# Second cross attention: value units between the score steps of a pair

**Profiler page.** One profiled execution on the slowest core, in us unless ns is written; L12 is line 12 of the kernel. 1 busy time (PEld: TensorE's weight loads), 2 busy tenths in 40 slices (PEclk: granted clock), 3 DMA queues, 4 the chain that ended last, 5 costly groups with the idle time before them and its releaser, 6 DMA issues.

```text
span 923.3 us, 19966 instructions; the slowest of 8 cores (912.3 to 923.3 us)
## 1 busy us (share of the span) xinstructions
PE 831.3 (90%) x8282; PEld 570.6 (62%) x8314; DVE 650.8 (70%) x987; ACT 545.2 (59%) x912; POOL 510.0 (55%) x413
## 2 busy tenths in 40 slices
PE   4788899999898988668997999999999999989998
PEld 2356444444444444568566778786868696968657
DVE  3985589899888882697456676777677777775332
ACT  1432566667676767893146858676767686762222
POOL 3676646767777675237100767585858584952000
PEclk9987788889999999677999999999999999999869
DMA  8999334232322402322610000000000000330000
GB/s 278 265 251 281 98 77 103 60 66 46 64 47 50 116 24 104 110 74 104 187 64 19 2 19 1 20 1 19 1 20 2 19 2 2 113 139 1 1 1 8
DMA packets 30890, 65.99 MB, mean 71 GB/s; under 512 B 4378, under 2 KB 20172, under 8 KB 27725
## 3 DMA queue, kind: packets, MB, share of 16 engines
q1 hardware_dynamic: 30800, 64.72, 25.3%
HBM read 53.67 MB, written 11.04 MB: 70 GB/s over the span
## 4 chain that ended last, share of the span: by engine, by line
PE 67%; DVE 22%; issue 4%; ACT 3%; DMA 3%; POOL 2%; SPq 0%; DVEq 0%; ACTq 0%; POOLq 0%
PE score_bank L1516 8%; PE score_bank L1521 6%; DVE WA L2164 6%; PE turn_bank L1579 6%; PE proj_bank L1344 5%; PE score_bank L1301 5%; PE proj_bank L1521 4%; PE turn_bank L1328 4%; PE score_bank L1567 2%; PE proj_bank L1516 2%; DVE RK L1931 2%; PE turn_bank L1323 2%; PE score_bank L1220 2%; DVE nm L1946 2%; PE proj_bank L1328 1%
## 5 line engine op out<-in xcount | busy, mean ns | idle before, releaser
L870 POOL TENSOR_TENSOR RV<-RV,RS 128x960 f32<-128x960 f32 x72 | 154.7, 2148 | 8.3
L861 POOL TENSOR_TENSOR RS<-RS 128x960 f32<-128x960 f32 (+1 forms) x31 | 57.9, 1879 | 137.2 <-ACT RS L1094 137.2
L772 POOL TENSOR_TENSOR RK<-RK 128x256 f32<-128x256 f32 (+1 forms) x141 | 96.8, 687 | 11.1
L1102 ACT ACTIVATE RS<-RS 128x960 f32<-128x960 f32 x96 | 90.4, 960 | 9.8 <-DVE RS L2140 8.1
L1931 DVE CUSTOM_DVE_ANT_0 RK<-score_bank,RS 128x1024 bf16<-128x1024 f32 x64 | 77.9, 1217 | 20.6 <-PE score_bank L1301 20.1
L1301 PE MATMUL score_bank<-RS,PT 96*128 96x512 bf16 x256 | 83.1, 408 | 7.7 <-DVE mpart L1931 7.6
L1931 DVE CUSTOM_DVE_ANT_0 OA<-score_bank,RS 128x1024 bf16<-128x1024 f32 x64 | 77.6, 1213 | 13.8 <-PE score_bank L1301 13.8
L1146 ACT ACTIVATE RS<-score_bank 128x960 f32<-128x960 f32 x64 | 62.2, 972 | 42.3 <-DVE WA L2164 26.5
L970 ACT ACTIVATE RK<-turn_bank 128x512 f32<-128x512 f32 x112 | 65.5, 598 | 26.0 <-PE turn_bank L1328 25.9
L1328 PE MATMUL turn_bank<-PT,RS 128*128 128x256 bf16 x352 | 71.3, 286 | 4.5 <-issue 2.6
L2140 DVE TENSOR_TENSOR RS<-RS,turn_bank 128x960 f32<-128x960 f32 x65 | 73.2, 1146 | 2.9 <-ACT RS L1094 2.9
(11 more groups left out here) (349 smaller groups left out, 1924.3 us busy)
## 6 DMA issues: line engine op xcount, KB each, us to landing
RX<-ctx_dram SPq DMA_DIRECT2D x16, 512.0 KB, 6.2
RS<-key_parts SPq DMA_DIRECT2D x16, 384.0 KB, 5.5
RX<-ctxT_dram SPq DMA_DIRECT2D x4, 1024.0 KB, 13.3
RS<-mask_dram SPq DMA_DIRECT2D x4, 1024.0 KB, 14.4
RS<-key_parts SPq DMA_DIRECT2D x16, 256.0 KB, 6.0
RS<-maskT_dram SPq DMA_DIRECT2D x4, 1024.0 KB, 10.4
context_normed<-RK SPq DMA_DIRECT2D x8, 512.0 KB, 3.0
RX<-context_normed SPq DMA_DIRECT2D x8, 512.0 KB, 9.8
```

Source lines behind the costliest of these rows:

```text
L772: tap(lambda: pool.tensor_tensor(dst, lo, hi, ALU.add))
L870: pool.tensor_tensor(run, step(0) if s_ == 1 else run, step(s_), ALU.add).then_inc(c_acc, 1)
L1102: act.activation(step(s_), step(s_), ACT.Exp, scale=SCL).then_inc(c_exp, 1)
```

**Old kernel.**

| | us |
|---|---|
| median of 3 runs | 927.83 (921.55 to 932.55) |
| profiled execution, its own time | 925.11 |
| its span, slowest core (6) | 923.3 |
| spans of the cores | 912.3 to 923.3 |
| PE busy in the span | 831.3 (90%) |
| DVE busy | 650.8 (70%) |
| ACT busy | 545.2 (59%) |
| POOL busy | 510.0 (55%) |

**Reference program.**

```python
def _L1_xattn_ref(image_embeds, latents, ...):
    x = layer_norm(image_embeds, ln1_g, ln1_b)      # 4096 context rows
    l = layer_norm(latents, ln2_g, ln2_b)           # 256 rows
    q = l @ Wq
    kv = jnp.concatenate([x, l], axis=1) @ Wkv      # 4352 keys, 16 heads of 64
    k, v = jnp.split(kv, 2, axis=-1)
    q, k, v = (to_heads(q), to_heads(k), to_heads(v))
    w = jnp.einsum('bhqd,bhkd->bhqk', q * scale, k * scale)
    w = jax.nn.softmax(w.astype(jnp.float32), axis=-1)
    out = jnp.einsum('bhqk,bhkd->bhqd', w, v)
    ...
    return out @ Wo
```

**Modification.** After the nine key units only the first two value units are made; the other seven stand each behind a score step (after steps 1, 3, 4, 6, 7, 9 and 10). Value units use the two banks of the third double bank in turn, and score steps the other two double banks, a ring of two. Weighing and scoring alternate by one step instead of two. Exponentials 6 to 11 go to ScalarE's part beside the score steps, and subtractions 7, 9 and 10 to VectorE's.

```diff
--- before.py
+++ after.py
@@ -86,18 +86,21 @@
 
 CHUNKS = 512 // NQ
 NSS = (NKC + CHUNKS - 1) // CHUNKS
-STEP_RING = 3
+STEP_RING = 2
 LEFT = NSS - STEP_RING
+VALUES_FIRST = 2
+VALUES_AT = {1: 2, 3: 3, 4: 4, 6: 5, 7: 6, 9: 7, 10: 8}
 RUN = NSS - 1 + 2
 ADDS = NSS - 1
-WEIGH_AHEAD = 2
 PQ = 2 * NQ
 
 BY_POOL = (2, 5, 8, 11)
 BY_POOL_LAST = (3, 7, 11)
 VALUES_BY_DVE = (2, 5, 8)
-EXPS_AT = {5: (0,), 6: (1,), 7: (2,), 8: (3,), 9: (4,), 10: (5,), 11: (6, 7), 12: (8,), 14: (9,), 16: (10,), 17: (11,)}
-LESS_AT = {4: (0,), 5: (1,), 7: (3,), 8: (4,), 9: (6, 7), 11: (9,), 14: (10,)}
+EXPS_AT = {5: (0,), 6: (1,), 7: (2, 3), 8: (4, 5)}
+EXPS_KEPT = {0: (6,), 1: (7,), 2: (8,), 3: (9,), 4: (10,), 5: (11,)}
+LESS_AT = {4: (0,), 5: (1,), 6: (3,), 7: (4,), 8: (6,)}
+LESS_MAX = {1: (7,), 2: (9,), 3: (10,)}
 OUT_AT_UNIT = 8
 POOL_ORDER = (("less", 2), ("less", 5), ("add", 1), ("less", 8), ("add", 2), ("less", 11)) + tuple(
     ("add", n) for n in range(3, NSS))
@@ -235,7 +238,7 @@
         UNIT_BANKS = [S0, S1, S2_, OP, *PJ]
 
         def unit_bank(e):
-            return UNIT_BANKS[e % UNIT_RING]
+            return UNIT_BANKS[e % UNIT_RING] if e < NKS else PJ[(e - NKS) % 2]
 
         def unit_width(e):
             if e < NKS:
@@ -1117,7 +1120,7 @@
 
             def units_taken(p):
 
-                for e in range(UNITS):
+                for e in range(NKS):
                     taken(p, e)
                     if e == TURN_AT:
                         on_diagonal(p - 1)
@@ -1136,6 +1139,8 @@
 
             def kept(p):
 
+                for n in range(VALUES_FIRST):
+                    taken(p, NKS + n)
                 for s_ in range(NSS):
                     if s_:
                         act.wait_ge(c_run, p * RUN + s_)
@@ -1144,6 +1149,10 @@
                     if p:
                         act.wait_ge(c_acc, (p - 1) * ADDS + max(s_, 1))
                     act.activation(step(s_), step_bank(s_), ACT.Copy).then_inc(c_kept, 1)
+                    if s_ in VALUES_AT:
+                        taken(p, NKS + VALUES_AT[s_])
+                    if p:
+                        exps_c(p - 1, EXPS_KEPT.get(s_, ()))
                     if s_ == SPLIT_AT and p + 1 < PAIRS:
                         pair_high(p + 1)
 
@@ -1164,8 +1173,7 @@
             for c in range(DC):
                 act.wait_ge(lat_done, DC + c + 1)
                 act.activation(latQ[:, 0, c, :], latQ_whole[:, c, :], ACT.Copy).then_inc(lat_done, 1)
-            for e in range(NKS - 1, UNITS):
-                taken(0, e)
+            taken(0, NKS - 1)
             kept(0)
             for p in range(1, PAIRS):
                 units_taken(p)
@@ -1499,8 +1507,14 @@
 
             def unit(p, e):
 
-                if e >= UNIT_RING:
+                if e >= NKS + 2:
+                    taken(p, e - 2)
+                elif e >= NKS:
+                    taken(p, 4 + e - NKS)
+                elif e >= UNIT_RING:
                     taken(p, e - UNIT_RING)
+                elif e >= 4 and p:
+                    taken(p - 1, UNITS - 1 - (e - 4))
                 elif p:
                     pe.wait_ge(c_kept, (p - 1) * NSS + LEFT + e // 2 + 1)
                 bank = unit_bank(e)
@@ -1554,10 +1568,7 @@
 
                 if s_ == 0:
                     pe.wait_ge(u_dve, by_dve(p, NKS - 1))
-                if s_ < STEP_RING:
-                    for j in range(2):
-                        taken(p, UNITS - UNIT_RING + 2 * s_ + j)
-                else:
+                if s_ >= STEP_RING:
                     pe.wait_ge(c_kept, p * NSS + s_ - STEP_RING + 1)
                 for i in range(width(s_) // NQ):
                     k = CHUNKS * s_ + i
@@ -1583,11 +1594,14 @@
 
             def scores_and_weigh(p):
 
-                for s_ in range(0, NSS, WEIGH_AHEAD):
-                    for n in range(s_, s_ + WEIGH_AHEAD):
-                        weigh_step(p - 1, n)
-                    for n in range(s_, s_ + WEIGH_AHEAD):
-                        score_step(p, n)
+                for n in range(VALUES_FIRST):
+                    unit(p, NKS + n)
+                for s_ in range(NSS):
+                    if p:
+                        weigh_step(p - 1, s_)
+                    score_step(p, s_)
+                    if s_ in VALUES_AT:
+                        unit(p, NKS + VALUES_AT[s_])
 
 
             def sum_terms(bank, x, first, last):
@@ -1636,12 +1650,9 @@
                                    start=(t == 0), stop=(t == NT - 1))
                 mm.then_inc(selected, 1)
             pe.wait_ge(lat_low, 2 * DC)
-            for e in range(NKS - 1, UNITS):
-                if e == UNIT_RING + SELECT_UNIT:
-                    pe.wait_ge(window_set, 2)
-                unit(0, e)
-            for s_ in range(NSS):
-                score_step(0, s_)
+            unit(0, NKS - 1)
+            pe.wait_ge(window_set, 2)
+            scores_and_weigh(0)
             for p in range(1, PAIRS):
                 units(p)
                 scores_and_weigh(p)
@@ -2165,6 +2178,11 @@
                     else:
                         dve.wait_ge(c_kept, p * NSS + 1)
                         dve.tensor_tensor(run, step_bank(s_), step(0), ALU.max).then_inc(c_run, 1)
+                    if s_ in VALUES_AT:
+                        taken(p, NKS + VALUES_AT[s_])
+                    if p:
+                        for n in LESS_MAX.get(s_, ()):
+                            less(p - 1, n)
                     if s_ == LOW_AT and p + 1 < PAIRS:
                         pair_low(p + 1)
                 dve.wait_ge(c_run, p * RUN + NSS - 1)
```

**Effect.** The kernel now needs 3.6% more time.

The changed kernel takes 962.93 us (median of 6 runs) against 925.67 us for the kernel before, measured beside it: a ratio of 1.0361, 95% interval 1.0302 to 1.0420. It is slower by about 33 us. The medians take in executions in a slower state of the chip, and the ratio compares fast ones alone.

A forecast was written before the change was run, and what follows sets the result against it. TensorE was taken as the bound, with a 44.5 us period per pair. Six pairs at +3.0 us (18), the second pair +0.5 and the first -4 gave together +14, so 942 us, range 930 to 952.

The forecast's parts named there:

- The division is no longer covered: Before a pair's first weighing: TensorE arrives near 655.0, the division ends near 658.3; wait about 3.3 us, six pairs.
- At the end of a pair a wait of 1.2 us: Next pair's first key unit waits for the copy of score step 10 instead of 9: 1.2 us, replacing a similar wait.
- The spreading can give back little more than the 1.2 us of idle: In the scoring and weighing stretch, spread value units fill TensorE's idle: at most about 1.2 us a pair.
- small idle: Per pair, a further 0.3 us taken off in the sum, beside the 1.2 us of idle given back.
- The sum: Per pair -1.2 - 0.3 + 3.3 + 1.2 = +3.0 us, six pairs 18; with the first two pairs, together +14.
- no matmul is removed: On TensorE over a pair: the matmuls stay, so spreading value units cannot give back much more than 1.2 us.
- The first pair gains about 4 us: First pair, no weighing: value units fill TensorE's idle beside VectorE's maxima (12 times 1.16); an estimate of -4 us.
- The second pair, with no division to wait for: Second pair, which has no division: claimed to become longer by about 0.5 us.

**Why the direction was right and the size too small.**

**Main cause.** The change spreads seven value units between the score steps of a pair, and that took away the work that covered VectorE's division of the pair before last. TensorE now waits 2.96 us for it in six of eight pairs, and in five of the six the clock then falls and costs another 1.56 us. With the division alone moved two units earlier in VectorE's order, a period fell from 50.8 to 46.7 us and the kernel from 1.036 to 1.012 (1.002 to 1.022) of the time before. A second cause is left, 2.2 us a pair: scoring, weighing and value matmuls alternate more finely, and TensorE is busy longer with the same matmuls.

One middle period in TensorE's time (us), from the traces:

| | busy | waits | period |
|---|---|---|---|
| before | 43.27 | 1.24 | 44.51 |
| after, division moved two units earlier | 45.45 | 1.25 | 46.70 |
| after | 47.01 | 3.79 | 50.80 |

From the first row to the third the waits grow by 2.55 us. Busy time grows by 3.74: 2.18 for the order (first to second row) and 1.56 for the clock (second to third). The second row has as much of waits as the first, so the ring of two score banks adds no waits once the division is out of the way.

**The division is no longer covered, about 3.3 us of wait in six pairs: right.** It is 2.96 us, in the place named, in pairs 3 to 8. The forecast walked VectorE's order with the old durations; it placed the start of weighing about 19.9 us after the pair's first key unit, and it came after 19.5 (670.88 - 651.38). The moved subtraction and exponential put the division's end off by 0.53 us and not by the forecast's 0.95, which is most of the difference. The other 2.4 us of the wait is cover that left with the value units.

**At the end of a pair a wait of 1.2 us, about as long as the one before: right in kind.** The next pair's first key unit waits 0.83 us for a copy of scores, against 0.9 before.

**The spreading can give back little more than the 1.2 us of idle: this held as a bound, but the forecast took it as given back.** It even took off 0.3 us more ("small idle"), though the old period has 1.24 us of waits in all. TensorE spent the idle, and more, on changes between kinds of matmul. In the kernel before, alternating by one step instead of two raised the busy time of a period from 43.27 to 44.58 us and used up the whole idle, and the kernel's time stayed the same (ratio 1.002).

**The sum keeps TensorE's busy time as it was, as "no matmul is removed": the step that failed.** It has no term for busy time at all and comes to +3.0 us a pair, where 6.3 was measured. The missing 3.3 are two terms of busy time, 2.18 and 1.56, less 0.45 on the waits (2.55 more, where 3.0 was forecast).
- The order, 2.2 us. A weighing step took 0.81 us behind another and 0.97 behind a score step, a score step 0.62 and 0.73, a value unit 1.34 and 1.45. All but the last were in TensorE's chain before the change, and the forecast averaged over them (24 matmuls are two weighing steps):

```profile
666.81 1.78 PE turn_bank L1579 x24
668.59 0.73 PE proj_bank L1567 x18
669.32 0.62 PE score_bank L1567 x18
```

The change adds 12 alternations a pair and 7 insertions of value units. In the kernel before, alternating by one step instead of two cost 0.11 us for each of 12 changes; 19 times 0.11 us is 2.1. The insertions were not tried alone, and their share rests on this price and on the 0.11 us by which an inserted value unit is longer. The Trainium skill, in "TensorEngine Tiling (Array Packing)", Key Properties, says that changing the tiling mode, and not just the tile, drains TensorE. The trace agrees in that the three kinds have three shapes (weights of 128 x 64, 64 x 128 and 128 x 128), and each change between them costs 0.09 to 0.16 us, while a change from key matmuls to others of the same weight shape, with other data and another type, costs nothing: twelve take 2.59 us either way. That the cost goes with the shape is so shown; that a drain is what takes the time is not.
- The clock, 1.56 us. After the wait of 2.96 us the granted clock over the next 5 us was 0.66, at the half level of 1.2 GHz for most of it, and the second weighing took 1.80 us where 0.97 is usual. With the wait filled by twelve matmuls, and the other engines at the same work, the clock was 1.00, the weighings were as usual, and every middle period 49.25 us. The Trainium skill, in "TensorE: Matmul & The Clock Gate", HAM oscillation, tells that waits between bursts of matmuls throttle the clock again, so that each burst begins cold. The trace agrees in part: in five periods of six the clock fell behind the wait of 2.96 us, and in one it stayed at 1.00.

**The first pair gains about 4 us: nearly.** It gained 3.25 (27.59 to 24.34). The second pair, with no division to wait for, lost 1.3 us and not 0.5: the order costs it too.

**The sum.** 942 us was forecast, 930 to 952. Measured is 962.93, outside the range. In this stage +14.5 us was forecast and 33.7 measured. Of the 19 us between, the clock makes 7.8 (five pairs; the stage fell from 347.1 to 339.3 us with the wait filled), and the order most of the rest (2.18 us in six pairs, less what the waits fell short of the forecast).

**What to carry to other kernels.**

When work is moved out of a stretch, ask what that stretch was covering on other engines: here about 9 us of value units hid a division that was not urgent until they left. When order changes on TensorE, the busy time is not a constant: price each group by its duration behind the kind that will now stand before it, and take the change of shape between groups as a cost that eats idle first and time after. A wait of some microseconds in front of dense matmuls may be charged twice, once as a wait and once as a lower clock behind it.

**What the runs showed of the hardware that was not expected.**

- A change between matmul groups of different weight shape costs 0.11 us on average (1.31 us for 12), and one between groups of the same shape nothing (2.59 us for twelve key matmuls whether float32 matmuls of the same weight shape follow or, by twice the 1.30 us of six, key matmuls); in the order of one step each, a weighing and a score step together take 1.69 us against 1.56 in pairs of steps.
- A wait of 2.96 us on TensorE is followed in five periods of six, on all eight cores, by a lowered clock (0.66 over the next 5 us on core 2); the same wait left it at 1.00 in the sixth, with a difference of 1.56 us in the period. With all value units ahead of the score steps, a wait of 2.12 us was followed by a clock of 0.50 in one or two periods of six.
- TensorE can be busy 1.31 us longer in a middle period with no change in the kernel's time (ratio 1.002), since the waits shrink by as much.
